# Rounding a table's first piece one chunk earlier in ScalarE's queue

## The diff under test

One constant is raised. `round_piece` of a table's first piece then stands ahead of chunk 12's copy in ScalarE's queue, no longer ahead of chunk 13's. Nothing else is moved; the last table's late half piece is rounded behind all chunks, as before.

```diff
-ACT_LEAD = 4
+ACT_LEAD = 5
```

## The computation

```python
NUM_TABLES, NUM_EMB, EMB_DIM, BAG, HIDDEN_OUT = 26, 12500, 64, 50, 512

def _mlp(x, w1, b1, w2, b2):
    h = relu(x @ w1.T + b1)
    return relu(h @ w2.T + b2)

dense_x = _mlp(dense_features, d_w1, d_b1, d_w2, d_b2)
pooled = jax.vmap(lambda tbl, idx: jnp.take(tbl, idx, axis=0).sum(axis=1))(emb_tables, sparse_features)
emb_x = jnp.transpose(pooled, (1, 0, 2)).reshape(B, -1)
logits = _mlp(jnp.concatenate([dense_x, emb_x], axis=1), o_w1, o_b1, o_w2, o_b2)
```

## The kernel as it stood

| | |
|---|---|
| time, median of 3 runs | 660.38 us (656.79 to 660.39) |
| the profiled execution's own time | 656.97 us |
| its span, slowest core (core 2) | 655.4 us; all cores 649.1 to 655.4 us |
| TensorE matmul busy | 593.6 us (91%) |
| VectorE busy | 592.4 us (90%) |
| ScalarE busy | 590.7 us (90%) |
| GpSimd busy | 519.1 us (79%) |
| ScalarE `take_counts`, L657, 384 times | 542.3 us, 1492 ns each |
| ScalarE `round_piece`, L627, 25 times | 41.8 us, 1673 ns each |
| the chain that ended last, by engine | DVE 24%, issue 22%, PE 21%, ACT 20%, POOL 7%, DMA 5% |

### Its profile

The page is one execution under the profiler, slowest core; times in us unless marked ns, Lnnn a source line. Parts: engine busy times, 40 slices in busy tenths (PEclk is TensorE's granted clock), DMA queues, the critical chain, the costliest instruction groups (busy, mean ns, idle before and its releaser), DMA issues.

```text
span 655.4 us, 15538 instructions; the slowest of 8 cores (649.1 to 655.4 us)
## 1 busy us (share of the span) xinstructions
PE 593.6 (91%) x5936; PEld 484.2 (74%) x5936; DVE 592.4 (90%) x353; ACT 590.7 (90%) x468; POOL 519.1 (79%) x303
## 2 busy tenths in 40 slices
PE   1879889989999999999999999999999999989997
PEld 1657677777687787787787877877877867868766
DVE  8889969999999999999998999999989999999943
ACT  3888889999999999999989999999999999999960
POOL 8889897988787988978877888888788888898110
PEclk9969889999999999999999999999999999999999
DMA  5356777787778698688679777777867777777730
GB/s 149 103 145 173 185 179 199 201 212 202 191 196 211 181 232 201 158 234 207 189 192 239 183 210 193 209 189 202 230 169 201 223 192 189 210 207 187 202 110 1
DMA packets 65306, 122.67 MB, mean 187 GB/s; under 512 B 33063, under 2 KB 34961, under 8 KB 65234
## 3 DMA queue, kind: packets, MB, share of 16 engines
q1 hardware_dynamic: 29778, 85.70, 43.3%
q0 software_dynamic: 33648, 34.28, 26.7%
q10 hardware_dynamic: 1808, 1.71, 1.0%
HBM read 94.04 MB, written 0.00 MB: 143 GB/s over the span
## 4 chain that ended last, share of the span: by engine, by line
DVE 24%; issue 22%; PE 21%; ACT 20%; POOL 7%; DMA 5%; DVEq 0%; ACTq 0%; POOLq 0%
ACT counts L657 14%; DVE hot_high L705 11%; PE acc L493 9%; DVE hot_low L705 7%; PE slots L471 7%; POOL bag_part L434 5%; ACT planes L627 5%; DVE planes L735 3%; PE hidden L540 3%; DMA hot_low<-hot_low 2%; DMA bag_part<-tables,bag_idx_sb 2%; PE acc L498 2%; DVE planes L748 1%; ACT high L603 1%; ACT feat_t L638 1%
## 5 line engine op out<-in xcount | busy, mean ns | idle before, releaser
L657 ACT ACTIVATE counts<-slots 128x1568 fp32r<-128x1568 uint8 x384 | 542.3, 1492 | 39.6 <-PE slots L471 36.2
L434 POOL DMA_INDIRECT bag_part<-tables,bag_idx_sb x200 | 451.9, 2260 | 61.3 <-issue 54.7
L493 PE MATMUL acc<-counts,planes 128*128 128x256 f32 x2030 | 315.9, 297 | 13.5 <-DVE planes L748 11.9
L493 PEld LDWEIGHTS acc<-counts,planes 128*128 128x128 f32 x2030 | 263.4, 191 | 18.3 <-issue 18.2
L471 PE MATMUL slots<-hot_low,hot_high 115*128 115x98 bf16 x3072 | 212.1, 212 | 43.5 <-DVE hot_low L726 13.9
L471 PEld LDWEIGHTS slots<-hot_low,hot_high 115*128 115x128 bf16 x3072 | 159.4, 99 | 118.9 <-issue 105.0
L705 DVE TENSOR_TENSOR hot_high<-iota,high 114x4096 f16<-114x4096 uint16 x96 | 219.4, 2285 | 0.0
L705 DVE TENSOR_TENSOR hot_low<-iota,low 114x3136 f16<-114x3136 uint16 x96 | 172.0, 1792 | 24.7 <-issue 12.8
L748 DVE TENSOR_TENSOR planes<-raw,planes 128x1792 fp32r<-128x1792 f32 (+1 forms) x73 | 147.0, 2013 | 16.2 <-ACT planes L627 11.2
L443 POOL DMA_DIRECT2D hot_low<-hot_low x88 | 82.4, 936 | 37.1 <-DVE hot_low L705 35.5
L498 PE MATMUL acc<-counts,raw 128*64 128x256 f32 x644 | 89.5, 387 | 0.0
(11 more groups left out here) (38 smaller groups left out, 57.1 us busy)
## 6 DMA issues: line engine op xcount, KB each, us to landing
raw<-tables SPq DMA_DIRECT2D x168, 448.0 KB
hot_low<-hot_low POOLq DMA_DIRECT2D x88, 306.2 KB
w<-ow_counted SPq DMA_DIRECT2D x24, 256.0 KB
bag_part<-tables,bag_idx_sb POOLq DMA_INDIRECT x200
idx<-pair_idx SPq DMA_DIRECT2D x12, 114.0 KB
raw<-dw_t ACTq DMA_DIRECT2D x1, 1024.0 KB, 9.1
w<-dense_t ACTq DMA_DIRECT2D x1, 512.0 KB, 6.2
w<-ow_gathered SPq DMA_DIRECT2D x4, 128.0 KB
```

The lines of the kernel that those rows point to most:

```text
L434: pool.indirect_dma_start(bag_part[:, i, j * D:(j + 1) * D], None, all_rows, bass.IndirectOffsetOnAxis(ap=bag_idx[:, n:n + 1], axis=0), co ...
L493: mm = pe.matmul(acc[:, 0:NB], planes[:, split % RING, first + r, :, :].rearrange("p s d -> p (s d)").bitcast(F32R), counted_row(t, a, r). ...
L657: act.activation(stored(t, k).bitcast(F32R).rearrange("p a r (i s) -> p a r i s", s=2), src, ACT.Copy) \
```

## Timing with the edit

The kernel now needs 1.2% more time.

| | before | after |
|---|---|---|
| median time, 10 runs each | 660.38 us | 668.28 us |
| after / before, 95% interval | | 1.0123 (1.0096 to 1.0150) |
| profiled execution, its own time | 656.97 us | 676.45 us |

The account below looks back on a forecast made before the run. VectorE and TensorE, not ScalarE, were taken to set a regular table's end. No work removed; 1.2 to 2.4 us lost in six tables, less than the 3.6 us between earlier runs: likeliest 661.0 us, range 656.0 to 664.0.

Parts of the forecast that it names:

- regular table: Table's end paced by VectorE and TensorE; ScalarE waits 0.35 us ahead of chunk 12 (17 of 24 tables); nothing gained.
- the margin at chunk 14: Chunk 12's copy ends at about 324.80, TensorE reaches chunk 14 at 324.97: about 0.2 us to spare, so no wait.
- The wait of 0.35 us that the rounding fills: ScalarE's idle time until chunk 12 is filled; the moved rounding was to fall into it, beginning 0.35 us earlier.
- VectorE then waits longer for chunk 15: End of table: subtraction up to 0.35 us earlier, then a longer VectorE wait for TensorE; no gain on the loop.
- ScalarE is behind at chunk 12: About 6 tables without ScalarE wait there: chunk 14's slot comes late, 0.2 to 0.4 us each, 1.2 to 2.4 us.
- The strongest way to the other side: Chunk 14 waits about 0.4 us in all 24 tables, 671 us; slower by over 1% was given 0.09.

## Afterwards

### Why the prediction was wrong

The prediction was 661.0 us, 656 to 664, no change. The kernel takes 668.28 us, 1.23% (0.96 to 1.50%) more. The main cause of the measured outcome is the earlier subtraction: the rounding ends earlier, VectorE subtracts earlier, and with that the load of the next table's first rows is released earlier and GpSimd issues its cast of the one-hots earlier, and at the start of most tables with an even number this cast then lands late. With the subtraction held back to its old place, and ScalarE's new order kept, the loss of 1.23% falls to 0.46% (0.14 to 0.78%), and the time is 661.23 us. Of the rest, about 3 us, only a part is shown to be ScalarE's order itself: with the table loads cut to a sixteenth in both kernels, so that there is next to nothing to collide with, the changed one still takes 659.24 against 655.98 us; some 1.3 us of that are waits of chunk 14 for its slot, and some 1.8 us lie in table 2, where TensorE waits for casts.

- *In a regular table nothing is gained or lost, as VectorE and TensorE set its pace and the margin at chunk 14 of about 0.2 us is enough.* This step held: in the tables 3 to 21 with odd numbers chunk 14 waits in 1 of 80 cases, and a regular table still takes 25.3 us. The wait of 0.35 us that the rounding fills had no value, and VectorE's idle time only moved behind its subtraction.
- *VectorE's subtraction comes earlier, VectorE then waits longer for chunk 15, and that is all.* This is the step that failed. The reasoning followed the engines and put at nothing what the subtraction's end lets go: SyncE's load into the rows just read, 448 KB, and GpSimd's cast, which in the six tables measured is issued 0.83 to 0.85 us behind that end on every core, before and after the change and also with the load or the subtraction held. In a table followed through both traces the load is issued 0.51 us ahead of chunk 15 where it was 0.08 us ahead, and the cast 0.24 us behind chunk 15's start where it was 0.68 us, while the next loads hang on TensorE's chunks and stay. On average the cast of the even tables takes 7.2 us from issue to last packet instead of 6.0 us, and chunk 4 waits 12.3 us per core instead of 5.4 us. With the table loads cut to a sixteenth it takes 4.0 us in both kernels and from table 3 on chunk 4 never waits: the collision is with the loads. The Trainium skill, "DMA: Bandwidth & Descriptors", section "Issuing engines are not separate DMA queues", says that transfers started by different engines run on the same DMA engines and interleave. The trace agrees: 4.0 us for the cast beside small loads, 6.0 to 7.2 us beside full ones.
- *In about six tables ScalarE is behind at chunk 12, and there chunk 14 loses 0.2 to 0.4 us: 1.2 to 2.4 us in all.* The mechanism held, the size did not. The number of such tables was read from the kernel before and taken as fixed; in the changed kernel the late casts make ScalarE late in more even tables, and chunk 14 waits in 9 tables of a core, 4.1 us in all. With the subtraction held back it is 5 tables and 2.1 us, which is the size forecast.
- *The strongest way to the other side: the margin is missing in all 24 tables, 671 us.* The time came near that number in another way. Chunk 14 waits almost only in even tables, in 9 of a core's tables and not in all 24, and more of the time is lost at chunk 4.

With the early rounding in odd tables alone the kernel took 0.72% more than before, with it in even tables alone 0.40% more: each part costs time without the other. The odd half has all of the late casts (12.0 us ahead of chunk 4) and next to no wait ahead of chunk 14 (0.3 us); the even half has the waits ahead of chunk 14 (1.9 us) and few more waits ahead of chunk 4 than before (6.8 us), but much of what it loses lies in table 2 (30.1 us against 26.8 us).

Three things stay open. Holding back only the load brings the ratio to 1.0081 (1.0047 to 1.0115) and not to the 1.0046 (1.0014 to 1.0078) of the held subtraction; the intervals overlap. In the traces the difference lies mostly in table 2 (29.3 against 27.5 us), where the first casts are made, and even the kernel before loses about 6 us there on 2 of 8 cores; how much of table 2 belongs to the change, one execution of each kernel does not show. What stretches the cast within the DMA queues is not settled either: on core 3 the load is issued 0.75 us ahead of the cast in both kernels, so it is not simply that the load gets in first; the pair moved against the loads that follow. Over the six kernels with full loads the cast takes 6.7 to 7.2 us where it is issued some 0.3 us ahead of the next load, which chunk 15 releases, and 6.0 to 6.2 us where it is issued behind it; whether this order is the reason was not tried by itself. And why the cast follows the end of VectorE's subtraction, no run shows.

### What to carry to other kernels

An instruction that is moved into idle time is not free when its end lets a transfer go: follow every semaphore that it or its next reader raises as far as the DMA queues, and see what else is in flight there. Semaphores are not all: the cast moved with the subtraction without one, which only the same distance in time in table after table shows. A count of late stages read from the trace of before is not a constant; a change that delays a transfer makes more of them. To part two such effects, hold the released step at its old place and keep the new order: one wait per effect splits the time.

### What the runs showed of the hardware

- The same cast of 306 KB, issued in the same way, took 4.0 us from issue to last packet beside small loads, 6.0 us beside full loads in the kernel before and 7.2 us in the changed kernel, where it was issued some 0.4 us earlier against the chunks that release the later loads: issued earlier, it ended later.
- GpSimd's cast followed VectorE's subtraction without a semaphore between them: in tables 8, 10, 14, 16, 20 and 22 it was issued 0.83 to 0.85 us behind the subtraction's end on all cores, in the kernel before, in the changed one and in each of the six made to test it, while the cast's one-hots were ready over 4 us before that end.
- Part of the wait ahead of chunk 4 is hidden in the kernel before: with the loads cut, 5.2 us of it per core go away, and the time falls by 0.44% (0.19 to 0.69%), 2.9 us.
